# Layer 1's attention: VectorE's third pair of half tiles taken from later groups, and a read of scores between a pair's last two passes

**Profiler page.** How to read it: one execution, slowest core, us unless ns; L and a number is a source line. 1 busy time by engine, 2 the same in 40 slices (tenths; PEclk the granted TensorE clock), 3 DMA queues, 4 the chain that set the end, 5 groups by cost and what they waited for, 6 DMA issues and landing times.

```text
span 5020.1 us, 83717 instructions; the slowest of 8 cores (5003.7 to 5020.1 us)
## 1 busy us (share of the span) xinstructions
PE 4008.7 (80%) x27827; PEld 1334.0 (27%) x28064; DVE 2982.0 (59%) x3841; ACT 3821.8 (76%) x3395; POOL 366.3 (7%) x402
## 2 busy tenths in 40 slices
PE   6747777777888899996998987777777777777768
PEld 3322222111111233333444432222222222222213
DVE  5663234343121233348773768888888888888873
ACT  4647878878999799965222469999999999999980
POOL 0131000000000000012001310000000000000001
PEclk9958988766555899998999999999999999999999
DMA  4158000001100200027233110000000000000008
GB/s 119 39 112 113 20 23 28 28 27 37 60 1 1 50 17 26 33 74 264 93 105 132 51 40 14 14 15 15 17 14 14 15 14 17 14 14 15 15 14 268
DMA packets 168695, 248.83 MB, mean 50 GB/s; under 512 B 68568, under 2 KB 111577, under 8 KB 166620
## 3 DMA queue, kind: packets, MB, share of 16 engines
q1 hardware_dynamic: 145788, 174.77, 11.8%
q0 software_dynamic: 22496, 68.70, 6.0%
HBM read 186.78 MB, written 91.75 MB: 55 GB/s over the span
## 4 chain that ended last, share of the span: by engine, by line
PE 40%; ACT 20%; DVE 17%; issue 16%; DMA 5%; POOL 1%; DVEq 1%; ACTq 0%; POOLq 0%; SPq 0%; another core or an unknown queue 0%
ACT l_PT L1695 10%; ACT l0a_PT L705 9%; PE l0f_PS L992 4%; PE l0f_PAV L1006 4%; PE l_PS L1631 4%; PE l0a_PS L582 3%; DVE l_wa L1736 3%; PE l_PLH L1327 3%; PE l_PAV L1653 3%; DVE l_u L1716 2%; PE g_PK L1866 2%; PE g_PV L1893 2%; PE g_PR L1879 2%; PE f_PP L636 2%; PE l0a_PAV L601 2%
## 5 line engine op out<-in xcount | busy, mean ns | idle before, releaser
L1695 ACT ACTIVATE l_PT<-l_PS,bound 128x1536 bf16<-128x1536 f32 (+1 forms) x1365 | 1812.9, 1439 | 108.3 <-PE l_PS L1631 107.9
L705 ACT ACTIVATE l0a_PT<-l0a_PS,bound 128x1536 bf16<-128x1536 f32 (+6 forms) x922 | 1096.3, 1260 | 201.3 <-PE l0a_PS L582 195.2
L1631 PE MATMUL l_PS<-l_qw,l_kT 64*128 64x512 bf16 x4096 | 686.3, 383 | 450.6 <-ACT l_PT L1695 283.7
L582 PE MATMUL l0a_PS<-l0a_qT,l0a_kT 32*128 32x512 bf16 (+3 forms) x2304 | 440.3, 480 | 170.1 <-ACT l0a_PT L705 157.6
L1653 PE MATMUL l_PAV<-l_PT,l_V 128*64 128x512 bf16 x3712 | 532.4, 389 | 0.0
L1054 ACT ACTIVATE l0f_PT<-l0f_PS,bound 128x1536 bf16<-128x1536 f32 (+1 forms) x330 | 476.2, 1501 | 62.1 <-PE l0f_PS L992 56.5
L1631 PEld LDWEIGHTS l_PS<-l_qw,l_kT 64*128 64x128 bf16 x4096 | 162.9, 93 | 986.2 <-issue 986.2
L1716 DVE TENSOR_SCALAR l_u<-l_PS,l_top 128x512 uint32<-128x512 f32 x384 | 286.7, 747 | 147.7 <-PE l_PS L1631 147.4
L1664 PE MATMUL l_PSM<-l_PT,l_ones 128*32 128x512 bf16 x3712 | 348.1, 389 | 0.0
L601 PE MATMUL l0a_PAV<-l0a_PT,l0a_V 128*32 128x512 bf16 (+3 forms) x2304 | 284.5, 484 | 49.3 <-DVE l0a_PT L733 45.8
L609 PE MATMUL l0a_PSM<-l0a_PT,l0a_ones 128*32 128x512 bf16 (+3 forms) x2304 | 290.4, 493 | 0.6 <-DVE l0a_sums L741 0.6
(11 more groups left out here) (241 smaller groups left out, 5030.4 us busy)
## 6 DMA issues: line engine op xcount, KB each, us to landing
l0q_x<-x SPq DMA_DIRECT2D x32, 512.0 KB, 3.4
tail_x<-x SPq DMA_DIRECT2D x32, 512.0 KB, 5.7
x<-tail_x SPq DMA_DIRECT2D x32, 512.0 KB, 3.7
g_x<-x SPq DMA_DIRECT2D x32, 512.0 KB, 4.6
a<-g_x POOLq DMA_DIRECT2D x32, 512.0 KB, 4.1
l_bc<-recs SPq DMA_DIRECT2D x128, 128.0 KB, 3.1
fin_x<-a SPq DMA_DIRECT2D x32, 512.0 KB, 6.4
out<-fin_x POOLq DMA_DIRECT2D x32, 512.0 KB, 6.1
```

The costliest lines, as they stand in the source:

```text
L582: ins = pe.matmul(B.PS[k % 2][:, 512 * i + lead:512 * i + 512], A.kT[r:r + 32, T * j + 128 * kt:T * j + 128 * kt + 128], A.qT[r:r + 32, T ...
L705: a.activation(cols(B.PT[k % A_NPT], cnt, lead), cols(B.PS[k % 2], cnt, lead), AF.Exp, bias=K.a0.cb[:], scale=1.0).then_inc(B.s_exp, 1)
L1631: ins = pe.matmul(B.PS[k % 2][:, o:o + 512], A.kT[v][64 * ii:64 * ii + 64, 128 * kt:128 * kt + 128], B.qw[n % 2][64 * ii:64 * ii + 64, :], ...
L1695: a.activation(B.PT[k % R_NPT][:, lo:hi], B.PS[k % 2][:, lo:hi], AF.Exp, bias=K.a1.cb[:], scale=0.125).then_inc(B.s_exp, 1)
```

**Starting point.**

| | before |
|---|---|
| time, median of 3 runs | 5024.3 us (5019.51 to 5027.59) |
| profiled execution: its time, and the span of its slowest core | 5021.67 us, 5020.1 us |
| spans of the 8 cores | 5003.7 to 5020.1 us |
| TensorE busy | 4008.7 us (80%) |
| ScalarE busy | 3821.8 us (76%) |
| VectorE busy | 2982.0 us (59%) |
| GpSimd busy | 366.3 us (7%) |

**Reference program.**

```python
xn = _layernorm(x, axis=-1)
q = (xn @ w_q).reshape(B, S, 16, 64).transpose(0, 2, 1, 3)
k = (xn @ w_k).reshape(B, S, 4, 64).transpose(0, 2, 1, 3)
v = (xn @ w_v).reshape(B, S, 4, 64).transpose(0, 2, 1, 3)
q = _apply_rope(q)
k = _apply_rope(k)
k = jnp.repeat(k, 4, axis=1)
v = jnp.repeat(v, 4, axis=1)
scores = jnp.einsum('bhqd,bhkd->bhqk', q, k) * scale
attn = jax.nn.softmax(scores, axis=-1)
out = jnp.einsum('bhqk,bhkd->bhqd', attn, v)
out = out.transpose(0, 2, 1, 3).reshape(B, S, D_MODEL) @ w_o
```

**Patch.** The third pair of half tiles is taken from whole even groups 7 and 8 of a window instead of 6 and 7. `ends`, which ran the last two passes of a pair, is split in `third` and `product`. Before, the order in a window was: read 3, `recips`, third pass and product of pair 0, read 4, bits of pair 1, read 5, third pass and product of pair 1, read 6, bits, third pass and product of pair 2. Now read 4 stands between the last two passes of pair 0, and read 5 between those of pair 1.

```diff
-R_DVE = ((0, 1), (3, 4), (6, 7))
+R_DVE = ((0, 1), (3, 4), (7, 8))
...
-    def ends(p):
+    def third(p):
         v.wait_ge(B.s_h, 5 * p + 4)
         v.scalar_tensor_tensor(B.wa[:], B.wb[:], R_POLY[1], B.mt[:], OP.add,
                                OP.mult).then_inc(B.s_h, 1)
+
+    def product(p):
         v.wait_ge(B.s_h, 5 * p + 5)
         if p >= 2:
             v.wait_ge(B.s_sm, R_FREED[-1 - (p - 2)])
...
         first(2 * p + 2)
         if n:
             recips(n - 1)
-        ends(p)
+        third(p)
         first(2 * p + 3)
+        product(p)
         bits(p + 1)
+        third(p + 1)
         first(2 * p + 4)
-        ends(p + 1)
+        product(p + 1)
         first(2 * p + 5)
         bits(p + 2)
-        ends(p + 2)
+        third(p + 2)
+        product(p + 2)
```

**After the run.** New time over old: 0.9898, so faster.

The changed kernel takes 4977.6 us at the median of five runs (4971.7 to 4992.8 in four of them) against 5024.35 us before: a ratio of 0.9898 with a 95% interval of 0.9861 to 0.9934, about 47 us saved. Runs in which one die worked at a clearly lower clock, here one of the five, are left out of all ranges and ratios.

The account below looks back on a forecast made before the run. ScalarE's exp over scores in layer 1's attention was taken to set the pace, idling 108.3 us. Ordinary windows' 53 us plus third windows' 3 make about 56, lowered to 52 for new small gaps: 4972 us, range 4946 to 5014.

Parts of the forecast that it names:

- Three gaps of 0.33, 0.26 and 0.64 us in an ordinary window go: Layer 1's attention, two windows in three: ScalarE's gaps after VectorE's fourth to sixth reads vanish, 43 x 1.23 = 53 us.
- Read 4 comes a pass earlier: Ordinary windows: VectorE's fourth read of scores comes about 1.2 us earlier, which covers ScalarE's gap of 0.33 us.
- read 5, a pass later in VectorE's order, has a later group to read: Ordinary windows: VectorE's fifth read comes one pass later, but its group is one period of about 3 us later.
- At the edge of every third window the first read costs about 0.5 us: Only two periods, about 5.5 us, against 7.6 us to the product's end; the next window's late first read costs ScalarE 0.5.
- these 21 windows gain some 3 us in sum: Third windows: edge losses against savings of 0.56 and about 0.3 us leave next to nothing, some 3 us.
- The second edge gap: Third windows' edges: TensorE's last values, the copies and second read are late; ScalarE's 1.24 us gap stays or reaches 1.45.
- The slower outcome, 5048 us: Later third pair delays reads in all 64 windows, 1.6 us lost against 1.23 saved; chance of slower by over 0.2%: 0.08.

**Why the prediction was right.**

The main cause of the measured 47 us: in the ordinary windows, 43 of 64, ScalarE no longer waits for score buffers that VectorE had read too late. With the change in these windows alone and the third windows left as they were, the stage of layer 1's attention (from the start of its first exp over scores to that of its last, mean of 8 cores) fell by 63.7 us, from 1917.8 to 1854.1; with the change in all windows it fell by 44.1. The forecast of 4972 us, against 4977.6 measured, had the mechanism. Two of its terms were off, the ordinary windows by 11 us too little and the third ones by 23 too much, and partly cancelled, so some of its closeness is luck.

- *Three gaps of 0.33, 0.26 and 0.64 us in an ordinary window go, 53 us in all.* They went: between two edges of third windows 62 exps run in 81.62 us without a gap. As a count of gaps the term was about right: before, those behind reads 4 to 6 of the ordinary windows make 49 to 52 us on each core (the one of 0.26 stands in a third to two thirds of these windows), and with the change in the ordinary windows alone ScalarE's idle time fell by 51.5 us. As a count of time it was too small, since the stage fell by 63.7. The other 12 us are busy time, and the rows suggest why. An exp that waits for nothing starts a little before the one ahead of it ends: 1365 operations of 1439 ns make 1964 us, of which 1812.9 were counted busy, 0.11 us of overlap each; after, 1457 ns and 1799.8 us make 0.14. A late read takes this overlap away before it makes a gap that can be seen, and the forecast counted gaps alone.
- *Read 4 comes a pass earlier, and read 5, a pass later in VectorE's order, has a later group to read.* This is the step on which both halves of the change depend, and it held. With the later groups alone the stage was 20.0 us longer than before, with the new order alone 51.8 us longer, and with both 44.1 us shorter. The order alone makes read 5 late, ScalarE waiting 2.1 us for it on the mean; the later groups alone put read 6 behind two whole passes of the pair ahead, where both together have one, and the edges of third windows pay 2.11 us.
- *At the edge of every third window the first read costs about 0.5 us and the second gap is 1.24 to 1.45, so that these 21 windows gain some 3 us in sum.* This is the term that was mis-sized most. The first gap is 1.43 us at most edges and 1.5 on the mean where the forecast had 0.5, which makes 21 us over the 21 windows; the two together are 3.0 us on the mean (63.8 us in 42 gaps on core 4) where the forecast had 1.7 to 2.0. The gaps saved inside these windows, 1.2 us each where it had 0.86, don't make up for it. The chain was read rightly: 7.61 us from the last read to the end of the product, against the 7.6 forecast. The prediction doesn't show how its 0.5 us came from that; what it doesn't name is the way behind the read, 0.26 us until TensorE starts on the scores and 0.71 more until ScalarE starts on them, and that ScalarE itself arrives earlier once its other gaps are gone (argued, not measured by itself). The third windows did not gain 3 us but lost 19.6: so much shorter was the stage when they alone went back to the old groups and order. With the next window's first read placed ahead of the product at these 21 edges the stage was 36.2 us shorter again, which shows that the read behind the product is what is waited for.
- *The second edge gap.* The forecast had 1.24 to 1.45 us. On core 4 TensorE's clock held at 12 of the 21 edges, and there the gap was 0.99 to 1.44 us, 1.1 on the mean; at the other nine the clock fell and the gap was 1.64 to 2.63. The windows view of core 4 after (us, busy of each engine, then the granted clock) at four edges:

```profile
3041.00:3047.00 6.00, 3.92 (x36) 1.21 (x36) 4.77 (x7) 4.79 (x4) 0.00 (x0) 1.00 0.05 3
3127.00:3135.00 8.00, 6.18 (x36) 1.44 (x36) 5.79 (x7) 5.14 (x4) 0.00 (x0) 0.60 0.04 3
3302.00:3309.00 7.00, 5.28 (x26) 1.13 (x26) 4.62 (x7) 3.88 (x3) 0.00 (x0) 0.54 0.01 1
3566.00:3574.00 8.00, 6.28 (x34) 1.36 (x32) 5.79 (x7) 5.11 (x4) 0.00 (x0) 0.50 0.05 5
```

ScalarE's second gap at these edges is 0.99, 1.94, 2.46 and 2.19 us. A granted clock of 0.50 is the lower of TensorE's two levels, 1.2 GHz of 2.4. Ahead of the fall TensorE stood idle 1.77 us for the first late read, and it idles again for the second; at the edges where the clock held it did so too. Had all 21 edges been like the twelve (1.43 and 1.1 us), the gaps would make 53 us and not 63.8, so about 10 us of the loss came with the lower clock, an estimate. The Trainium skill, "TensorE: Matmul & The Clock Gate", Part 1, says that the clock gate passes either half of the pulses or all, by how busy the array has been of late; the 0.50 and 1.00 here agree.

- *The slower outcome, 5048 us, if every window's edge lost 1.6 us.* It did not come. With both parts in place, ordinary windows have three periods at their edge and show no gap there; with the later groups alone one ordinary edge in two shows a gap, of 0.26 us.

**What to carry to other kernels.**

Where one engine's reads free a buffer for another, list for each read when its data is there, when it must be done, and what stands ahead of it in the engine's order; then move data and order together, since here either one alone made the stage 20 or 52 us longer and both made it 44 us shorter. Work the list out for every phase of the tiling: one window in three had a period less at its edge and paid back 20 us, and a single read moved over a product there brought 36. Count the whole way back to the engine that sets the pace, the restart of the producer included (0.97 us here), not only the late engine's own chain.

**What the runs showed of the hardware.**

- A wait of under 2 us for another engine can be followed by a lower clock. TensorE on core 4 after, at one edge of a third window, waits for VectorE's two reads:

```profile
3301.95 0.61 PE L1631 MATMUL l_PS<-l_qw,l_kT 64*128 64x512 bf16 x4 [1.78 <-DVE l_u L1716]
3302.49 0.56 PE L1653 MATMUL l_PAV<-l_PD,l_V 128*64 128x512 bf16 x2
...
3306.29 1.03 PE L1631 MATMUL l_PS<-l_qw,l_kT 64*128 64x512 bf16 x4 [1.72 <-DVE l_u L1716]
3307.26 1.92 PE L1653 MATMUL l_PAV<-l_PT,l_V 128*64 128x512 bf16 x8
```

Four matmuls of scores take 0.61 us behind the first wait and 1.03 behind the second; eight of the values took 1.92 us, and 1.05 at full clock. The slower matmuls begin behind the first wait, at 3302.49 (0.56 us for two, 0.41 at full clock), ahead of the second. Before the change TensorE had the second of these waits alone (0.19 and 1.73 us), and the mean granted clock over such an edge (from 1 us ahead of the exp that follows the first read to the one that follows the second) was under 0.97 at 21 of 168 edges (21 on each of 8 cores) and nowhere under 0.86. With the change the waits are 1.77 and 1.73 us, and it was under 0.97 at 95 of the 168, mostly 0.5 to 0.7. With the first read put earlier they are 0.37 and 1.72, and it was so at 26, nowhere under 0.83. So the added first wait brings the fall, though at two edges in five the same waits left the clock where it was; what decides between them stays open.
- The final projection ran slower on two of eight cores in the profiled execution after. Both rows are of core 0, the first after (matmuls of 437 ns at the median), the second before (379 ns):

```profile
4850.00:4980.00 130.00, 130.00 (x493) 53.65 (x492) 42.26 (x62) 0.00 (x0) 16.00 (x30) 0.81 0.73 246
```

```profile
4895.00:5000.00 105.00, 105.00 (x482) 47.31 (x481) 37.92 (x58) 0.00 (x0) 15.46 (x29) 0.99 0.88 287
```

With a granted clock of 0.81 the projection took 136 to 137 us on cores 0 and 1, and 112 to 116 us on the six others. It sets this execution's 4992.8 us and has nothing to do with the change as far as the runs show. The same page of the Trainium skill, in its Part 1, tells of a limiter that takes a die's clock to 13/16, which is 0.81; here two cores of the die had it and two had not.
- Once in a window a pass of VectorE that otherwise takes 1.23 us took about 2.1, always in the window's second pair: on core 4 after it was the second pass of the polynomial in 30 windows and the third in 32. In all 62 the slow pass ran beside GpSimd's product of 128x512, of which a window has one; that this is the cause was not tried by itself.
